# Edge network of a graph kernel: the third layer one tile earlier, and GpSimd's difference one gather earlier

## What was changed

The fourth step of the edge network (the third layer) moves from tile 4 to tile 3, on TensorE and on ScalarE, which read the same table. GpSimd's subtraction follows the gather for tile 4 of the next pair, and stands ahead of the gather for tile 5. No work is added or left out.

```diff
-            STEP_AT = {0: 0, 1: 1, 2: 2, 4: 3}
+            STEP_AT = {0: 0, 1: 1, 2: 2, 3: 3}
...
                             gather(turn, 1 - b, i)
-                            if i == 5:
+                            if i == 4:
                                 low_h3(p + 1, 1 - b)
```

## What the kernel has to compute

```python
h = edge_feats                                    # [E, 8]
for W in (W_mlp1, W_mlp2, W_mlp3):
    h = SILU_2MOM * silu(h @ W / sqrt(W.shape[0]))    # [E, 64]
tpw = h @ W_mlp4 / sqrt(64)                       # [E, 4 * 128]
w1, w2, w3, w4 = split(tpw, 4, axis=-1)
s0, s1 = x0[sender], x1[sender]
p1 = w1 * s0 * y0
p2 = (w2 * s0)[:, :, None] * y1[:, None, :]
p3 = w3[:, :, None] * s1 * y0[:, None, :]
p4 = w4 * einsum('eum,em->eu', s1, y1) / SQRT3
m0, m1 = concatenate([p1, p4], -1), concatenate([p2, p3], 1)
msg0, msg1 = segment_sum(m0, receiver), segment_sum(m1, receiver)
```

## The kernel as it stood

| what | value |
|---|---|
| time, median of 3 runs | 1145.66 us (1139.87 to 1146.82) |
| time of the profiled execution | 1143.28 us, span 1141.5 us |
| TensorE matmul busy | 1057.2 us, 93% |
| DVE, ACT, POOL busy | 694.6, 453.4, 428.1 us |
| granted TensorE clock, mean | 0.973 |
| scatters of the edge loop | first at 596.1 us, last at 901.4 us |
| busy in 688 to 722 us (two pairs) | PE 32.88, DVE 28.09, ACT 21.47, POOL 17.70 us of 34; clock 1.00 |

### Its profile

How to read it: one execution, slowest core, us unless ns; L and a number is a source line. 1 busy time by engine, 2 the same in 40 slices (tenths; PEclk the granted TensorE clock), 3 DMA queues, 4 the chain that set the end, 5 groups by cost and what they waited for, 6 DMA issues and landing times. The chain is left out here.

```text
span 1141.5 us, 23007 instructions
## 1 busy us (share of the span) xinstructions
PE 1057.2 (93%) x7149; PEld 758.6 (66%) x7181; DVE 694.6 (61%) x1739; ACT 453.4 (40%) x1139; POOL 428.1 (38%) x347
## 2 busy tenths in 40 slices
PE   4999978889999999999769999999999989999998
PEld 3444457677887887887546676676666845954883
DVE  8849879836125134133367888888878748714753
ACT  3010049733023023122135666666666416711650
POOL 5777777024271280460045455455455100000000
PEclk9999989999999999999868999999999989999999
DMA  8010000032032122120046666666555120000000
GB/s 281 14 43 9 10 10 8 0 111 74 2 109 73 37 73 73 37 73 0 5 129 168 165 177 179 165 166 161 147 152 150 36 74 1 1 1 0 2 1 37
DMA packets 66717, 84.29 MB, mean 74 GB/s; under 512 B 37938, under 2 KB 41074, under 8 KB 66419
## 3 DMA queue, kind: packets, MB, share of 16 engines
q0 software_dynamic: 15616, 39.34, 12.8%
q1 hardware_dynamic: 51058, 44.43, 12.8%
HBM read 78.29 MB, written 5.44 MB: 73 GB/s over the span
## 5 line engine op out<-in xcount | busy, mean ns | idle before, releaser
L1177 PEld LDWEIGHTS bank<-msg,ohy 128*64 128x64 f32 x1440 | 156.8, 138 | 46.5 <-issue 46.5
L1068 POOL DMA_INDIRECT shared<-xup_dram,rb x144 | 136.8, 950 | 124.3 <-DVE msg L1369 78.2
L1177 PE MATMUL bank<-msg,ohy 128*64 128x128 f32 x1440 | 178.5, 278 | 2.2 <-issue 2.1
L1180 PE MATMUL bank<-msg,ohy 128*64 128x128 f32 x1440 | 178.6, 278 | 0.0
L1180 PEld LDWEIGHTS bank<-msg,ohy 128*64 128x64 f32 x1440 | 156.8, 138 | 0.0
L1271 ACT ACTIVATE ohy<-oh,rb 128x64 f32<-128x64 f32 x576 | 146.5, 335 | 20.1 <-PE bank L1180 18.3
L294 POOL DMA_INDIRECT records<-rec,pos_i x128 | 136.0, 1063 | 41.1 <-issue 41.1
L1369 DVE TENSOR_TENSOR msg<-bank,shared 128x768 f32<-128x768 f32 x144 | 136.4, 947 | 0.0
L336 PE MATMUL bank<-ohs,ohd 128*128 128x512 bf16 x480 | 109.3, 379 | 4.9 <-DVE ohs L529 3.2
L336 PEld LDWEIGHTS bank<-ohs,ohd 128*128 128x128 bf16 x512 | 49.9, 98 | 64.6 <-DVE ohs L529 4.2
L172 POOL TENSOR_SCALAR wA_hi<-stage 128x2048 fp32r<-128x2048 f32 x7 | 13.4, 1920 | 165.7 <-PE bank L736 165.7
(11 more groups left out here) (277 smaller groups left out, 2256.4 us busy)
## 6 DMA issues: line engine op xcount, KB each, us to landing
w_sb<-in_L_gnn_W_dram SPq DMA_DIRECT2D x12, 512.0 KB
stage<-in_L_gnn_Wq_dram SPq DMA_DIRECT2D x4, 1024.0 KB, 5.2
stage<-in_L_gnn_Wk_dram SPq DMA_DIRECT2D x4, 1024.0 KB, 7.3
stage<-in_L_gnn_Wv_dram SPq DMA_DIRECT2D x4, 1024.0 KB, 5.1
stage<-in_L_gnn_Wskip_dram SPq DMA_DIRECT2D x4, 1024.0 KB, 5.0
stage<-in_L_gnn_Wlin_dram SPq DMA_DIRECT2D x4, 1024.0 KB, 5.3
shared<-xup_dram,rb POOLq DMA_INDIRECT x144, 3.6
records<-rec,pos_i POOLq DMA_INDIRECT x128
```

The source lines that it names most:

```text
L1068: pool.indirect_dma_start(sg[:, i, :], None, xup_dram.ap()[:, :], bass.IndirectOffsetOnAxis(ap=rb[:, b, i, R_SRC:R_SRC + 1].bitcast(I32), ...
L1177: pe.matmul(bank[0:GW, col * MUL:(col + 1) * MUL], rows[:, y, :], m[:, blk, :], start=(k == 0 and n in (0, 4)), stop=(k == FT - 1 and n >= ...
L1180: mm = pe.matmul(bank[GW:P, col * MUL:(col + 1) * MUL], rows[:, y, :], m[:, blk, :], start=(k == 0 and n == 0), stop=(k == FT - 1 and n == ...
```

## Expected

The prediction took TensorE to pace the edge loop, stalled once a pair for GpSimd's h_lo; 10.6 us of waits removed less 2 us for second breaks gives 8.6 us less, 1137 us, between 1132 and 1144 us.

## Timing with the edit

Faster: a run takes 0.94% less time than it did.

The kernel after takes 1134.3 us (median of 11 runs, 1133.46 to 1139.25) against 1145.66 us before (11 runs, 1139.87 to 1149.39): a ratio of 0.9906, with a 95% interval from 0.9888 to 0.9924. By this ratio 0.94% or 10.8 us are gone; the medians lie 11.4 us apart. The prediction said 1137 us, between 1132 and 1144, and within 1%.

What follows compares the result with a forecast made beforehand.

Steps and rivals of the forecast that it cites:

- The forecast of 0.62 us: Edge loop: TensorE's wait for GpSimd's h_lo, 0.62 us a pair, goes entirely, 17 x 0.62 = 10.6 us.
- No new wait at the layer's new place: TensorE after scatter 2: hB is ready at 708.55, scatter 2 ends near 709.0, so the third layer follows at once.
- What is given back: TensorE between scatters: weights and third layer make two breaks instead of one, costing some 0.1 us a pair, 2 us in all.
- DVE's later flush: DVE's flush after scatter 5 moves back about 0.5 us; it had waited 0.57 us, and TensorE needs it only ending scatter 6.
- The rival path: Scatter 6: TensorE waits for the later 0.97 us flush, about 1 us a pair; 8 us more, 1154 us; no chance given.
- GpSimd's place in the queue: GpSimd reaches h_lo after gather 4 without waiting; h_lo ends near 713.0, some 1.4 us before TensorE wants it.
- The sum: Whole kernel: stall removed less what is given back, 10.6 - 2 = 8.6 us less, 1137 us.

## Review

### Why the prediction was right

**The main cause.** TensorE paces the edge loop, and in each of 17 pairs it stood still for GpSimd's low part h_lo. With the third layer one tile earlier, the chain (the layer, then hC and h_hi on ScalarE, then h_lo on GpSimd) starts one scatter and one weight group earlier and ends 1.7 us before TensorE asks. The waits went from 10.6 us in 17 pieces to 0.4 us in one, the pair from 17.02 to 16.53 us, and the kernel from 1145.66 to 1134.3 us. With the layer moved alone the pair is 16.53 us too; with GpSimd's part moved alone it stays at 17.02 us and the kernel at a ratio of 0.999. With the 17 later subtractions left out and the layer at its old place the pair takes 16.38 us, which shows the wait's whole price, 0.64 us a pair. The forecast of 0.62 us is close partly by luck: it was an average over 17 waits, one of them 1.51 us long, and the steady wait in the timeline before is 0.56 us.

**No new wait at the layer's new place: right.** The forecast had hB ready about half a us before scatter 2 ends. It was ready at 705.51, scatter 2's last product starts at 705.84, and the layer follows at 706.04.

**What is given back: right in kind, a little small.** The forecast was 0.1 us a pair for the second break between scatters; it is 16.53 - 16.38 = 0.15 us, so 2.5 us in all and not 2. The two timelines give 0.16 us for the same stretch of work (4.44 us against 4.28).

**DVE's later flush: right.** The rival path, on which it would stop TensorE by about 1 us a pair, didn't come about. The flush (DVE adding the sums into acc) behind scatter 5 did lose its spare 0.57 us, yet TensorE has no wait for it in the steady pairs, and one of 0.3 us in the whole loop, in its last pair. The rival had taken both instructions of the flush, 0.97 us, as holding the extra bank. Only the first, 0.28 us, does: it ends at 712.47, when scatter 6 begins, and TensorE wants the bank some 0.9 us later, for the last fifth of that scatter.

**GpSimd's place in the queue: incomplete.** The forecast said that GpSimd reaches the subtraction without waiting behind gather 4, which holds: h_hi is ready at 708.47, gather 4 ends at 708.53 and h_lo starts at 708.55. It did not ask what happens when GpSimd is late. In every trace GpSimd once pauses 2.25 us between the first two gathers of a pair, and h_lo can then come late. With the subtraction behind gather 5 that cost TensorE 1.80 and 1.81 us in two traces, and behind gather 4 0.36 us in two. So the second edit, which does nothing alone, adds to the first: 1134.54 against 1139.08 us side by side (ratios to the kernel before 0.9933 and 0.9950, whose intervals overlap). The Trainium skill, "TensorE: Matmul & The Clock Gate", section "Architectural detail: the array is 16× 32×32, not 1× 128×128", says of GpSimd that its queue is strictly first in, first out. The traces agree: the subtraction behind gather 5 started 12.1 us into the pair with the pause and 9.9 us into the pair ahead of it, so it moved back with the gathers in front of it.

**The sum: right in kind, a little small.** 10.6 - 2 = 8.6 us was foretold; by the ratio it is 10.8 us (interval 8.7 to 12.8 us). The loop of the trace gives 10.1 us: 8.2 us of pairs, 0.7 us in pairs that were late before, and a rest of about 1 us that fits a clock that rose sooner at the loop's start. The sum had no term for the late pairs or for the clock. The spans of the two traces differ by 8.6 us, the very number foretold, which is luck: the changed kernel lost 1.5 us of its gain ahead of the loop, where its granted clock was lower for a few us.

The clock's moment isn't the change's doing as far as the runs show. In the two traces of the changed kernel it rose 6 to 7 us behind the loop's first scatter, in those of the other kernels 6.6 to 9.8 us, with the layer early or not. It also scatters from execution to execution of one kernel, and the time with it: the kernel before took 1139.59 us at a mean granted clock of 0.978 and 1150.23 us at 0.965. At one and the same mean clock of 0.973, on one chip, three executions of the kernel before took 1143.89 to 1146.24 us and three of the changed kernel 1134.29 to 1134.77 us, so some 10 us of the gain owe nothing to a better mean clock. Of these, 8.2 + 0.7 us are accounted for; the rest, about 1 us, is open.

### What to carry to other kernels

When the pacing engine waits at one place for a chain over three engines, look for the head of the chain: here, moving its first link earlier by one step of the pacing engine took the whole wait, as every link's input was ready, and cost one more break in that engine's stream, 0.15 us. A link in another engine's queue wants some slack: put it ahead of whatever can come late. Price a lost wait by more than its length once it is long, since the clock may fall behind it.

### What the runs showed of the hardware

A stop of TensorE of about 0.6 us in every pair left the granted clock at 1.00. One of 2.38 us in nearly every pair (the subtraction behind gather 6) was followed by 0.50 in 16 of 17 pairs; in the pair read above this lasted about 3.4 us (from the three windows behind the stop, 2 x (1.7 x 0.31 + 2.0 x 0.50 + 2.0 x 0.09)) and cost 1.6 us on top. The first of the 17 stops, 2.39 us long, left the clock at 1.00. So did one of 1.80 us in one trace, while one of 1.81 us was followed by 0.50 in another: the length of the stop alone doesn't tell what the clock will do. The Trainium skill, "TensorE: Matmul & The Clock Gate", section "HAM oscillation — how this bites in real kernels", tells of a loop in which each turn's wait for a DMA throttles the clock again. The kernel with the late subtraction did the same in 16 of its 17 waits for GpSimd.

GpSimd's pause of 2.25 us between its first two gathers of a pair came once in each trace, at 819 to 878 us. The profile puts it down to a message of DVE, but in the other pairs of the changed kernel's trace the same gather follows the first after 0.30 us, and no message of DVE ends in between. What causes the pause wasn't tried and stays open.
